# A state-space layer as array tiles: dt, x_proj and layer norm products side by side, table groups moved, one conv tap on ScalarE and GpSimd

### Which function is being tuned?

```python
def _L0_conv_ref(hidden_states, in_proj_w, conv_w, ...):
    x = hs @ in_proj_w.T
    xs = conv3x3_depthwise(x, conv_w) + conv_b
    xs = xs * jax.nn.sigmoid(xs)
    x_dbl = xs_seq @ x_proj_w.T
    dt, Bs, Cs = jnp.split(x_dbl, [R, R + DSTATE], axis=-1)
    delta = jax.nn.softplus(einsum(dt, dt_w[0]) + dt_b)
    dA = jnp.exp(delta[..., None] * A[None, :, None, :])
    dBu = (delta * u)[..., None] * Bs[:, None, :, :]
    _, states = jax.lax.associative_scan(comb, (dA, dBu), axis=2)
    y = einsum(states, Cs) + D_param * u
    y = (y - mu) * jax.lax.rsqrt(var + 1e-05) * ln_g + ln_b
    out = y @ out_proj_w.T
```

### Which lines change?

- `x_proj`: the weights are padded from 56 to 64 columns; even tiles go to output partitions 0 to 63, odd ones to 64 to 127, of a `p_dt` bank. A new product with `fold` (an identity plus an identity with its halves swapped) adds the halves and leaves the sum twice. It runs one slot later (13, 13 and 14 instead of 9, 11 and 14 for the three quarters, the fold at 15).
- `dt`: tiles are handled in pairs, one from partitions 0 to 47 and one from 64 to 111, one right behind the other, in the middle of the slot.
- Layer norm: the products with `ones` both stand behind the wait for the square; the two with `pick` use partitions 32 to 63 and 0 to 31.
- ScalarE: the order in the slot is conv centre, square, `D*u`, second decay pair, evacuation, a new `CT` (tap (2,2)), then Silu and Softplus with their table loads, then the first decay pair.
- Conv: VectorE does 7 taps; GpSimd adds `CT`.
- The Newton step for the reciprocal root has one PSUM operand in every operation.
- The `delta` ring has 5 buffers instead of 6.

```diff
@@ -372,7 +378,7 @@
         def ucol(i):
             return UY[:, i % NU, :]
 
-        TAPS = [(dy, dx) for dy in range(3) for dx in range(3) if (dy, dx) != (1, 1)]
+        TAPS = [(dy, dx) for dy in range(3) for dx in range(3) if (dy, dx) not in ((1, 1), (2, 2))]
...
@@ -452,17 +458,17 @@
...
+                def delta_pair(i, S):
+                    pe.wait_ge(s_xd, i // K + 1)
+                    wait(pe, s_delta, i)
                     wait(pe, s_var, norms_before(S))
-                    h, jj = divmod(j, HALF)
-                    nc.tensor.matmul(p_dt[:, i % 2, :], dtt[64 * h:64 * h + R, jj * P:(jj + 1) * P],
...
-                def in_proj(i, S, group):
+                    wait(pe, s_rstd, norms_before(S))
+                    for h in range(2):
+                        jj = (i % K) // 2
+                        nc.tensor.matmul(p_dt[:, h, :], dtt[64 * h:64 * h + R, jj * P:(jj + 1) * P],
+                                         XD[64 * h:64 * h + R, :], start=True, stop=True).then_inc(s_dt, 1)
+
+                def in_proj(i, fold_of):
...
                     n = hi - lo - off
                     for t in range(XT):
-                        if t == 3 and group is not None:
-                            delta_proj(NSP * group + 2, S)
-                            delta_proj(NSP * group + 3, S)
+                        if t == 2 and fold_of is not None:
+                            fold_xproj(fold_of)
                         last = nc.tensor.matmul(p_in[:, 0:n], WR[:, i % NW, t, :], XN[:, t, off:off + n],
                                                 start=(t == 0), stop=(t == XT - 1))
                     last.then_inc(s_inp, 1)
+
+                def fold_xproj(c):
+                    pe.wait_ge(s_xe, c + 1)
+                    nc.tensor.matmul(p_dt[:, 1, :], fold[:], XD[:], start=True, stop=True).then_inc(s_xf, 1)
...
+                    if new is not None and S % K:
+                        in_proj(new, to_fold if within else None)
                     if group is not None:
-                        delta_proj(NSP * group, S)
...
+                        delta_pair(NSP * group, S)
...
                         pe.wait_ge(s_y, i + 1)
+                        pe.wait_ge(s_sq, i + 1)
                         nc.tensor.matmul(p_y, ones32[:], ucol(i), start=(j == 0), stop=(j == K - 1))
-                        pe.wait_ge(s_sq, i + 1)
                         nc.tensor.matmul(p_sq, ones32[:], SQ[:], start=(j == 0), stop=(j == K - 1))\
                           .then_inc(s_ln, 1)
+                    c, m, h = half_at(S)
+                    if c is not None:
+                        out_proj(c, m, range(h * HALF, h * HALF + 3))
+                    if group is not None:
+                        delta_pair(NSP * group + 2, S)
+                    if c is not None:
+                        out_proj(c, m, range(h * HALF + 3, (h + 1) * HALF))
                     c = chunk_at(S, S_LN)
...
                     if c is not None:
                         pe.wait_ge(s_ls, c + 1)
                         pe.wait_ge(s_delta, deltas_by(S))
-                        nc.tensor.matmul(p_dt[:, 0, :], pick[:, 1, :], LS[0:64, :], start=True, stop=True).then_inc(s_mean, 1)
-                        nc.tensor.matmul(p_dt[:, 1, :], pick[:, 0, :], LS[0:64, :], start=True, stop=True).then_inc(s_e2, 1)
+                        nc.tensor.matmul(p_dt[:, 0, :], pick[32:64, :], LS[32:64, :], start=True, stop=True)\
+                          .then_inc(s_mean, 1)
+                        nc.tensor.matmul(p_dt[:, 1, :], pick[0:32, :], LS[0:32, :], start=True, stop=True)\
+                          .then_inc(s_e2, 1)
...
                         for k in range(4 * q, 4 * q + 4):
-                            last = nc.tensor.matmul(p_xp, xpt[:, k, :], ucol(c * K + k),
-                                                    start=(k == 0), stop=(k == K - 1))
-                        if q == 2:
-                            last.then_inc(s_xp, 1)
+                            h = k % 2
+                            last = nc.tensor.matmul(p_dt[64 * h:64 * h + 64, 0, :], xpt[:, k, :], ucol(c * K + k),
+                                                    start=(k < 2), stop=(k >= K - 2))
+                            if k >= K - 2:
+                                last.then_inc(s_xp, 1)
...
@@ -592,19 +614,56 @@
                 for S in range(SLOTS):
                     if S == S_NORM1:
                         norm1_scalar(0, 0, 0)
-                    i = tile(S, L_CONV)
+                    c = chunk_at(S, S_LN + 1)
+                    if c is not None:
+                        act.wait_ge(s_mean, c + 1)
+                        act.wait_ge(s_e2, c + 1)
+                        nc.scalar.activation(LS[:], p_dt[:, 0, :], ACT.Square).then_inc(s_msq, 1)
+                    b = tile(S, L_CONV)
+                    if b is not None:
+                        j = b % K
+                        act.wait_ge(s_vev, b + 1)
+                        wait(act, s_hin, hins(b))
+                        wait(act, s_zero, zeros(b))
+                        wait(act, s_rowev, first_rows(b))
+                        wait(act, s_tap, len(TAPS) * b)
+                        nc.scalar.activation(rows(p_cv[:]), win_view(b, 1, 1), ACT.Identity,
+                                             bias=convb[:, j:j + 1], scale=cwt[:, j, 4:5]).then_inc(s_tap0, 1)
+                    i = tile(S, L_SQ)
                     if i is not None:
-                        j = i % K
-                        act.wait_ge(s_vev, i + 1)
-                        wait(act, s_hin, hins(i))
-                        wait(act, s_zero, zeros(i))
-                        wait(act, s_rowev, first_rows(i))
-                        wait(act, s_tap, len(TAPS) * i)
-                        nc.scalar.activation(rows(p_cv[:]), win_view(i, 1, 1), ACT.Identity,
-                                             bias=convb[:, j:j + 1], scale=cwt[:, j, 4:5]).then_inc(s_tap0, 1)
+                        act.wait_ge(s_y, i + 1)
+                        wait(act, s_ln, i)
+                        nc.scalar.activation(SQ[:], ucol(i), ACT.Square).then_inc(s_sq, 1)
+                    c = chunk_at(S, S_XP[2] + 1)
+                    if c is not None:
+                        act.wait_ge(s_xf, c + 1)
+                        nc.scalar.activation(XD[:], p_dt[:, 1, :], ACT.Copy).then_inc(s_xd, 1)
+                    i = tile(S, L_SCAN)
+                    if i is not None:
+                        act.wait_ge(s_du, i + 1)
+                        nc.scalar.activation(ucol(i), ucol(i), ACT.Copy, scale=Dp[:, i % K:i % K + 1])\
+                          .then_inc(s_skip, 1)
+                        decay(i, 2)
+                        decay(i, 3)
+                    if S % K == 0 and S < NT:
+                        load_norm(S // K)
+                    c = chunk_at(S, S_LN + 1)
+                    if c is not None:
+                        act.wait_ge(s_vare, c + 1)
+                        nc.scalar.activation(p_dt[:, 0, :], LS[:], ACT.Ln).then_inc(s_lv, 1)
+                        act.wait_ge(s_lv, c + 1)
+                        nc.scalar.activation(p_dt[:, 0, :], p_dt[:, 0, :], ACT.Exp, scale=-0.5).then_inc(s_rs0, 1)
+                    new = tile(S, 0)
+                    if new is not None and S % K:
+                        evacuate(new)
+                    if b is not None:
+                        j = b % K
+                        wait(act, s_conv, b)
+                        nc.scalar.activation(rows(CT[:]), win_view(b, 2, 2), ACT.Copy, scale=cwt[:, j, 8:9])\
+                          .then_inc(s_ct, 1)
                     if S >= 6 and S % 4 == 2 and (S - 6) // 4 < NT // 4:
                         q = (S - 6) // 4
-                        act.wait_ge(s_tap, len(TAPS) * 4 * (q + 1))
+                        act.wait_ge(s_conv, 4 * (q + 1))
                         o = UY[:, 4 * q % NU:4 * q % NU + 4, :]
                         nc.scalar.activation(o, o, ACT.Silu).then_inc(s_silu, 1)
                         nc.scalar.preload_act_table_set(EXPSET)
@@ -614,51 +673,19 @@
                         for i in range(NSP * q, NSP * (q + 1)):
                             softplus(i)
                         nc.scalar.preload_act_table_set(EXPSET)
-                    i = tile(S, L_SCAN)
-                    if i is not None:
-                        decay(i, 2)
-                        decay(i, 3)
-                    i = tile(S, L_SQ)
-                    if i is not None:
-                        act.wait_ge(s_y, i + 1)
...
-                        wait(act, s_ln, i)
-                        nc.scalar.activation(SQ[:], ucol(i), ACT.Square).then_inc(s_sq, 1)
-                    c = chunk_at(S, S_LN + 1)
-                    if c is not None:
-                        act.wait_ge(s_vare, c + 1)
-                        wait(act, s_ov, XT * c)
```

(129 more changed lines are left out.)

34 lines of the change are left out of this document (8 added, 26 removed).

### What did one profiled run look like?

The page is one execution under the profiler, slowest core; times in us unless marked ns, Lnnn a source line. Parts: engine busy times, 40 slices in busy tenths (PEclk is TensorE's granted clock), DMA queues, the critical chain, the costliest instruction groups (busy, mean ns, idle before and its releaser), DMA issues. The chain is left out here.

```text
span 4547.0 us, 36299 instructions
## 1 busy us (share of the span) xinstructions
PE 3989.6 (88%) x10696; PEld 1863.9 (41%) x10696; DVE 3392.3 (75%) x4430; ACT 2000.9 (44%) x3150; POOL 2041.4 (45%) x977
## 2 busy tenths in 40 slices
PE   5777898988989888998989889898786998999899
PEld 4322233333333333333333333332233854888377
DVE  4798989989898978989898988989762345323543
ACT  1255554544555444454555445444431443134521
POOL 0056665666666655656666666666760000000000
PEclk7888899999999989999999999999798998999889
DMA  6321222222322222222322222221224311341123
GB/s 240 104 99 65 63 85 73 90 79 74 101 74 84 75 74 75 87 79 74 99 74 87 75 87 80 74 101 55 65 70 162 102 69 56 125 153 56 56 84 111
DMA packets 162682, 402.04 MB, mean 88 GB/s; under 512 B 13260, under 2 KB 24268, under 8 KB 157496
## 3 DMA queue, kind: packets, MB, share of 16 engines
q1 hardware_dynamic: 162488, 399.73, 26.7%
HBM read 334.93 MB, written 64.75 MB: 88 GB/s over the span
## 5 line engine op out<-in xcount | busy, mean ns | idle before, releaser
L485 PE MATMUL p_in<-xn,win_ring 128*128 128x512 f32 (+1 forms) x2304 | 1096.2, 625 | 63.2 <-ACT v_slots L582 32.5
L527 PE MATMUL p_op<-uy,wout_ring 128*128 128x512 f32 x2304 | 1093.0, 626 | 12.9 <-DVE x_res L750 12.9
L737 DVE SCALAR_TENSOR_TENSOR p_cv<-v_slots,conv_w,p_cv 128x512 f32<-128x512 f32 x1344 | 1011.2, 752 | 110.5 <-ACT p_cv L603 81.4
L711 DVE TENSOR_TENSOR_SCAN p_da<-p_da,state,g_ring 128x512 f32<-128x512 f32 x672 | 826.5, 1276 | 201.8 <-issue 146.5
L674 POOL TENSOR_TENSOR g_ring<-g_ring 128x1024 f32<-128x1024 f32 x192 | 452.6, 2357 | 1088.9 <-DVE g_ring L721 1088.9
L687 POOL TENSOR_TENSOR g_ring<-du,B_bc 128x2048 f32<-128x2048 f32 x192 | 875.6, 4560 | 2.5 <-DMA B_bc<-bc_scratch 2.4
L561 ACT ACTIVATE p_da<-delta,A 128x512 f32<-128x512 f32 x768 | 499.5, 683 | 810.2 <-DVE g_ring L721 808.2
L485 PEld LDWEIGHTS p_in<-xn,win_ring 128*128 128x128 f32 x2304 | 451.1, 201 | 677.6 <-issue 641.6
L527 PEld LDWEIGHTS p_op<-uy,wout_ring 128*128 128x128 f32 x2304 | 443.8, 199 | 684.2 <-issue 631.3
L511 PE MATMUL p_lx<-sq,ones 128*32 128x512 f32 x384 | 228.4, 680 | 304.4 <-ACT sq L625 304.3
L721 DVE TENSOR_TENSOR g_ring<-p_da,C_bc 128x1024 f32<-128x1024 f32 x384 | 470.3, 1225 | 2.3 <-DMA C_bc<-bc_scratch 1.2
(11 more groups left out here) (151 smaller groups left out, 4157.9 us busy)
## 6 DMA issues: line engine op xcount, KB each, us to landing
win_ring<-in_win SPq DMA_DIRECT2D x192, 384.0 KB, 3.1
wout_ring<-wout_scratch SPq DMA_DIRECT2D x192, 384.0 KB, 3.5
xc<-x_scratch SPq DMA_DIRECT2D x32, 1536.0 KB, 6.9
x_res<-in_x SPq DMA_DIRECT2D x96, 256.0 KB, 3.4
x_scratch<-x_res SPq DMA_DIRECT2D x96, 256.0 KB, 4.0
out<-xc SPq DMA_DIRECT2D x16, 1536.0 KB, 5.8
xn<-in_x SPq DMA_DIRECT2D x12, 1536.0 KB, 6.9
B_bc<-bc_scratch SPq DMA_DIRECT2D x16, 1024.0 KB, 5.0
```

What stands on the lines that cost most here:

```text
L485: last = nc.tensor.matmul(p_in[:, 0:n], WR[:, i % NW, t, :], XN[:, t, off:off + n], start=(t == 0), stop=(t == XT - 1))
L527: last = nc.tensor.matmul(p_op[:], OR[:, e % NO, k - h * HALF, :], ucol(c * K + k), start=(k == 0), stop=(k == K - 1))
L711: nc.vector.tensor_tensor_scan(bank, bank, G[:, i % NG, n, :], init, ALU.mult, ALU.add)\
L737: nc.vector.scalar_tensor_tensor(rows(dst), win_view(i, dy, dx), cwt[:, j, 3 * dy + dx:3 * dy + dx + 1], rows(p_cv[:]), ALU.mult, ALU.add) ...
```

### How long did it take before?

| what | us |
|---|---|
| device time, median of 3 | 4548.36 (4547.67 to 4548.67) |
| the profiled execution, its time | 4548.82 |
| its span in the trace | 4547.0 |
| mean granted TensorE clock | 0.921 |
| PE busy | 3989.6 (88%) |
| DVE busy | 3392.3 (75%) |
| ACT busy | 2000.9 (44%) |
| POOL busy | 2041.4 (45%) |

### What happened to the run time?

New time over old: 0.9307, so faster.

The changed kernel takes 4231.28 us (median of four runs, 4223.02 to 4247.30) against 4548.51 us: a ratio of 0.9307, 95% interval 0.9283 to 0.9330, 317 us less. The profiled execution took 4233.8 us with a span of 4232.0.

The account below looks back on a forecast made before the run. TensorE and VectorE were taken to bound layer 0, the busier busy for nine tenths of a slot of about 15.2 us; 1.5 us less in some 190 slots is 280: 4548 - 280 = 4268, said as 4270, between 4180 and 4400.

Parts of the forecast that it names:

- VectorE's load: Layer 0: one tap less (0.75 us a slot) and a faster Newton step (0.6) take VectorE from 15.1 to about 13.8 us.
- The layer norm step's reason: Newton step: its 4604 ns operation waits for GpSimd on the SBUF side; a PSUM operand returns about 7 us a chunk.
- TensorE's waits: Layer 0: TensorE's wait for the square, 124.9 us or 1.3 a slot, its largest, should mostly go.
- TensorE's tiles: dt and x_proj products run at once and halve, saving 1.0 us a slot; the fold costs 0.1; load 14.9 to 14.0.
- ScalarE's order: Chunk's end: shorter x_proj and the new order take back perhaps half of VectorE's 5.96 us wait behind ScalarE.
- The slot: Layer 0's work on one tile: from 16.7 us to about 15.2, 1.5 us less in some 190 slots.
- the two leaders: TensorE and VectorE, layer 0's near-limits, busy for 358.59 and 362.22 of 400 us.
- The way to a slower kernel: GpSimd's sum before Silu and ScalarE's tap before softplus delay scans over 1.5 us a slot: about 4600 us; slower, chance 0.05.

Follow-up runs that it names:

- the last run: Changed kernel with table groups ahead of the second decay pair, dt pairs where they stood before, and the square behind that decay pair: 4406.85 us.

### Why was the prediction right, and which step of it missed?

The prediction said 4270 us, 4180 to 4400, faster; 4231 us were measured, against 4549 before. The main cause is that VectorE has less to do, and beside it, as large by the runs, stands the order of ScalarE's and TensorE's work. Undoing either costs 176 of the 317 us gained.

**VectorE's load: right.** It said 1.3 us less in each slot, 0.75 from the tap and 0.6 from the layer norm step. VectorE's busy time fell by 252 us, 1.3 us in each of 192 slots (a slot is the work on one tile). By the books, 252 of the 317 us gained are VectorE's busy time and 65 its idle time (1156 us before, 1091 after); that is a sum and no proof. The proof is the run with the tap and the layer norm step both put back: it took 4407 us, 176 more, and VectorE was busy for 96% of a stretch in layer 0. Alone the two cost 62 and 60 us, for 141 and 73 us of busy time; together 176, for 237. Idle time takes up much of the first load, and the second, put on top of the tap, cost 114 us for 96 us of busy time.

**The layer norm step's reason: right, its worth alone less.** Its operations on SBUF operands took up to 4.6 us. The kernel before, around one of them:

```profile
1714.14 2.36 POOL L674 TENSOR_TENSOR g_ring<-g_ring 128x1024 f32<-128x1024 f32 x1 [10.33 <-DVE g_ring L721]
...
1719.37 4.95 POOL L687 TENSOR_TENSOR g_ring<-du,B_bc 128x2048 f32<-128x2048 f32 x1
...
1719.99 4.61 DVE L800 TENSOR_SCALAR ln_sums<-ln_sums 128x512 f32<-128x512 f32 x1
```
```profile
1706.89 0.43 DVE L773 TENSOR_SCALAR ln_msq<-ln_msq 128x512 f32<-128x512 f32 x1
```

VectorE's operation of 4.61 us starts inside GpSimd's of 4.95 and ends 0.3 us behind it, 1724.60 against 1724.32. VectorE's other one, of the same kind and size, falls into the 10.33 us in which GpSimd was idle, and takes 0.43 us. With one operand in PSUM it takes 0.69 us at every time (691 to 692 ns in 16 executions). The Trainium skill, "SBUF — State Buffer", Who interferes with whom, says that when VectorE runs in a mode that uses two ports, whoever issues first gets the pair of ports shared by VectorE and GpSimd for the whole instruction and the other fully blocks. The trace agrees: the 4.61 us end with GpSimd's operation. "VectorE: DVE Perf Modes", Why PSUM operands drop a tier, again of the Trainium skill, says that a PSUM operand caps a float32 operation at the single rate; 0.43 against 0.69 us agrees in direction. So PSUM makes the operation slower by itself and faster beside GpSimd. Put back on SBUF alone in the changed kernel the step cost 73 us of VectorE's busy time, not the 114 that the two traces differ by (180.7 and 66.4 us for its six operations), since it then met other operations of GpSimd.

**TensorE's waits: the step that missed.** The prediction had TensorE's largest wait, 1.3 us a slot for the square, mostly go, and TensorE's waits with it. The square's wait did fall, from 304 to 66 us, but the wait for VectorE's residual sum rose from 13 to 199 us: TensorE now runs ahead of VectorE and is held by it. TensorE's idle time stayed nearly the same, 557 us before and 542 after, and its busy time fell by 299 us. The wait that vanished was still worth having: with the square put late, in a kernel that had the table groups early already, another 76 us were lost.

**TensorE's tiles: right in kind, and the load came out too high.** The prediction halved the dt and x_proj products by running two at once in different parts of the array, and took TensorE's load from 14.9 to 14.0 us a slot, 0.9 less. dt fell from 200.7 to 113.4 us and x_proj from 177.9 to 92.7, 172 us or 0.9 a slot. But TensorE's busy time fell by 299 us, 1.6 a slot: the two `ones` products of layer norm, which the prediction counted only as a wait, now run at once too and keep TensorE busy for 149 us less. With dt and x_proj partly in series again (84 us more of TensorE's busy time) the kernel lost only 42 us; the `ones` products were not undone, and what they are worth in time is open.

**ScalarE's order: mis-sized.** The prediction gave it perhaps half of a 5.96 us wait at each chunk's end, some 50 us over 16 chunks, and counted none of that in the sum. Moving ScalarE's table groups (Silu and Softplus with their table loads) back ahead of the second pair of decays and TensorE's dt pairs with them, with no engine's work changed, cost 100 us, and with the square late as well 176, as much as the whole relief of VectorE. Undone one by one the three parts give 176 + 176 + 42 = 394 us, more than the 317 gained. Either each part is worth more when the others are there, or the last run goes beyond the kernel before; the runs do not part the two. VectorE's relief and the tiles with the order undone (in 14 of 16 chunks, and with a longer wait of TensorE for the square than the kernel before had, 420 against 304 us) leave 141 us of the 317, and so do the order and the tiles without VectorE's relief.

**The slot: 15.2 us forecast, 14.4 measured, and a slip in the sum.** The rule was that the busier of the two leaders is busy for nine tenths of a slot. By the prediction's own loads that is TensorE with 14.0 us, which gives 15.6 us and 4330 to 4340 us in the sum; 15.2 follows from VectorE's 13.8. That 4270 came so near is in part luck: two slips on TensorE, its load too high and then left out, cancel. Measured, VectorE leads with 13.3 us a slot before TensorE's 12.6 (14.5 and 14.2 before). The slot was also read too long at both ends: the stretch it came from has slots of 16.7 us where all 192 have 16.2 in the mean, and VectorE's share was assumed to stay as it was. From the first decay to the last it was busy for 2791.33 of 3114 us before and for 2550.77 of 2774 after, 90 and 92%:

```profile
282.00:3056.00 2774.00, 2419.14 (x5974) 936.05 (x5974) 2550.77 (x3159) 1647.13 (x2529) 2241.01 (x1144) 0.93 0.28 88
```

**The way to a slower kernel did not open.** GpSimd's sum and ScalarE's tap lengthened both queues (GpSimd 228 us, ScalarE 111 us more), but the scans waited for GpSimd for only 0.3 us in all. Their waits for ScalarE did rise, from 73 to 122 us, but all their waits together fell from 223 to 171.

### What carries over to other kernels?

Where two engines are each busy for nine tenths, undo one part at a time and put the time lost beside the busy time of the leader: here 60 of 73 us, 62 of 141 us, and 176 of 237 us came back, which says how much idle time was there to take up the load. An operation of VectorE that takes several times its usual length beside GpSimd is worth moving to a PSUM operand, though that form is slower on a free port. An engine that serves the leader between two of its steps should do its long jobs (here two table loads and a group, about 5 us) in the gap in which the leader has other work: that order, together with the place of TensorE's dt pairs, was worth 100 us.

### What did the runs show of the hardware that was not expected?

The length of one `tensor_scalar` on SBUF depends on what GpSimd runs when it starts: 0.43 us when GpSimd is idle, 4140 ns in the mean (4603 in the median) in the kernel before for the one of the Newton step, and 1253 ns in the mean for the same one in the kernel with the step put back. A saving taken from the difference of two traces does not hold for an edit that shifts the moment.

A wait that is left can cost twice. In the changed kernel two stretches of the same twelve records of `in_proj`, TensorE's product for a new tile:

```profile
1609.19 5.42 PE L490 MATMUL p_in<-xn,win_ring 128*128 128x512 f32 x12 [0.79 <-ACT v_slots L604]
```
```profile
1626.73 8.27 PE L490 MATMUL p_in<-xn,win_ring 128*128 128x512 f32 x12 [4.51 <-ACT v_slots L604]
```
and the granted clock of the two stretches (PEclk is the third field from the end):
```profile
1609.20:1614.60 5.40, 5.40 (x14) 2.25 (x16) 5.33 (x7) 0.00 (x0) 5.23 (x3) 1.00 0.19 75
1626.80:1634.90 8.10, 8.10 (x12) 3.21 (x12) 7.96 (x11) 0.00 (x0) 2.35 (x1) 0.65 0.00 0
```
After 4.51 us of idle time the products run at a mean granted clock of 0.65 of 2.4 GHz, part of them at 1.2, and take 2.85 us longer than those after 0.79 us, which run at 1.00 of it. That is one pair of stretches; how many others are like them was not counted.
